# A transformer layer on eight cores: V of chunk 0 and the sums of V ahead of chunk 1's projections, with other weights in the merge of TensorE's work

## The diff under test

In the stream of projections V of chunk 0 comes before the `qk` steps of chunk 1, `vs` comes after the fifth pair of chunk 1 instead of after chunk 2's `qk`, and V of chunk 1 comes after chunk 1's `qk`. In `order()`, `vs` is ready after V of chunk 0, not of chunk 1. The constants of the merge have other values. What each step does is the same.

```diff
-RESHAPE = 240
+RESHAPE = 40
...
 def projection_steps():
-    out = []
-    for ps in (range(0, 4), range(4, 8)):
-        for c in range(2):
-            out += [("qk", p, c, w) for p in ps for w in range(2)]
-    out += [("v", tt, hf) for tt in range(8) for hf in range(2)]
+    out = [("qk", p, c, w) for c in range(1) for p in range(4) for w in range(2)]
+    out += [("qk", p, 0, w) for p in range(4, 8) for w in range(2)]
+    out += [("v", tt, hf) for tt in range(4) for hf in range(2)]
+    out += [("qk", p, 1, w) for p in range(4) for w in range(2)]
+    out += [("qk", 4, 1, w) for w in range(2)]
+    out += [("vs",)]
+    out += [("qk", p, 1, w) for p in range(5, 8) for w in range(2)]
+    out += [("v", tt, hf) for tt in range(4, 8) for hf in range(2)]
     for c in range(2, 4):
         out += [("qk", p, c, w) for p in range(NP) for w in range(2)]
-        out += [("vs",)] * (c == 2)
         out += [("v", tt, hf) for tt in range(4 * c, 4 * c + 4) for hf in range(2)]
...
-AHEAD, CAP = 250, 1000
-IDLE = {"ACT": 0.5, "DVE": 0.3, None: 0.0}
-WEIGHT = {"tail": 900, "value": 700, "score": 1000, "maximum": 800, "projection": 100}
+AHEAD, CAP = 750, 1250
+IDLE = {"ACT": 0.15, "DVE": 0.1, None: 0.0}
+WEIGHT = {"tail": 1100, "value": 100, "score": 200, "maximum": 200, "projection": -100}
...
         if k == "vs":
-            return max(got(("v", 7, 1)), got(("xs", 3)))
+            return max(got(("v", 3, 1)), got(("xs", 3)))
```

## The computation

```
x: 8 x 2048 x 1024, 16 heads of 64
q, k, v = x @ w_qkv.T, per head
a = clip(where(causal, q k^T / 8, -inf), -100, 100)
e = exp(a - max(a));  p = e / (sum(e) + 1e-6);  p = p + 1e-8;  p = p / sum(p)
x = layernorm(x + (p v) @ w_proj.T)
P = x @ U1                     # 1024 -> 256
H = gelu(P @ V1 + b1)          # 256 -> 4096, tanh form
Q = H @ U2                     # 4096 -> 256
x = layernorm(x + Q @ V2 + b2) # 256 -> 1024
```

## The kernel as it stood

| | |
|---|---|
| time, median of 3 runs | 914.88 us (914.71 to 917.95) |
| the profiled execution | 916.61 us, span of its slowest core 915.1 us |
| spans of the 8 cores | 906.4 to 915.1 us |
| TensorE (PE) busy | 828.3 us (91%) |
| VectorE (DVE) busy | 557.2 us (61%) |
| ScalarE (ACT) busy | 540.4 us (59%) |
| mean granted TensorE clock, slowest core | 0.978 |

### One profiled run, no edit

One profiled execution on the slowest core, in us unless ns is written; L12 is line 12 of the kernel. 1 busy time (PEld: TensorE's weight loads), 2 busy tenths in 40 slices (PEclk: granted clock), 3 DMA queues, 4 the chain that ended last, 5 costly groups with the idle time before them and its releaser, 6 DMA issues.

```text
span 915.1 us, 17546 instructions; the slowest of 8 cores (906.4 to 915.1 us)
## 1 busy us (share of the span) xinstructions
PE 828.3 (91%) x5728; PEld 314.2 (34%) x5728; DVE 557.2 (61%) x635; ACT 540.4 (59%) x762; POOL 142.6 (16%) x186
## 2 busy tenths in 40 slices
PE   3999999999999999999999989999988988888794
PEld 1444333433333333322323333222332323222483
DVE  2647555656676556766668775667776656751715
ACT  1332222466566656577767557778456787666676
POOL 4000000121001014310001530000540000320400
PEclk9999999999999999999999999999999999999997
DMA  8999550010000026001113301113201100503202
GB/s 132 168 173 116 58 91 3 2 25 1 2 1 1 2 50 182 1 1 47 47 47 140 91 2 47 47 66 139 74 1 47 48 1 1 186 1 100 85 2 93
DMA packets 9876, 53.05 MB, mean 58 GB/s; under 512 B 1216, under 2 KB 1216, under 8 KB 6720
## 3 DMA queue, kind: packets, MB, share of 16 engines
q0 software_dynamic: 2592, 17.83, 13.3%
q1 hardware_dynamic: 7200, 34.10, 11.3%
HBM read 61.36 MB, written 12.58 MB: 81 GB/s over the span
## 4 chain that ended last, share of the span: by engine, by line
PE 75%; DVE 8%; ACT 6%; issue 6%; DMA 4%; POOL 1%; DVEq 0%; SPq 0%; ACTq 0%; POOLq 0%
PE PU L552 13%; PE AVP L665 8%; PE PU L536 7%; PE PU L647 7%; PE PU L565 6%; PE AVP L670 5%; PE PU L720 5%; PE PU L651 5%; PE PU L733 4%; PE PU L683 3%; DMA xr<-xr 2%; ACT pt L1003 2%; PE PU L604 2%; PE PU L758 2%; DVE xr L926 2%
## 5 line engine op out<-in xcount | busy, mean ns | idle before, releaser
L1003 ACT ACTIVATE pt<-PU 128x1024 bf16<-128x1024 f32 (+1 forms) x320 | 282.0, 895 | 161.8 <-PE PU L651 152.4
L863 DVE TENSOR_REDUCE mxs<-PU 128x2 f32<-128x1024 f32 x192 | 234.5, 1225 | 146.5 <-PE PU L536 139.1
L1103 POOL TENSOR_SCALAR_AFFINE_SELECT pt<-pt 128x256 bf16<-128x256 bf16 x128 | 53.4, 419 | 590.6 <-ACT pt L1003 589.9
L552 PE MATMUL PU<-x_bf,wqk_bf 128*128 128x512 bf16 x512 | 121.0, 383 | 16.4 <-DMA wqk_bf<-wqk 15.1
L665 PE MATMUL AVP<-pt,v_all 128*64 128x512 bf16 (+3 forms) x640 | 118.8, 369 | 11.2 <-DVE q_all L898 5.0
L647 PE MATMUL PU<-q_all,k_all 64*128 64x512 bf16 (+3 forms) x640 | 115.2, 356 | 11.9 <-ACT pt L1003 4.5
L651 PE MATMUL PU<-negm,c 64*128 64x512 bf16 (+3 forms) x640 | 113.8, 349 | 0.0
L670 PE MATMUL AVP<-pt,ones 128*64 128x512 bf16 (+3 forms) x640 | 112.1, 351 | 0.0
L536 PE MATMUL PU<-k_all,q_all 64*128 64x512 bf16 (+3 forms) x576 | 97.6, 352 | 12.3 <-ACT pt L1003 4.8
L552 PEld LDWEIGHTS PU<-x_bf,wqk_bf 128*128 128x128 bf16 x512 | 46.3, 98 | 75.5 <-issue 26.1
L665 PEld LDWEIGHTS AVP<-pt,v_all 128*64 128x64 bf16 x640 | 36.1, 107 | 101.9 <-issue 94.7
(11 more groups left out here) (97 smaller groups left out, 885.7 us busy)
## 6 DMA issues: line engine op xcount, KB each, us to landing
w<-w SPq DMA_DIRECT2D x12, 1024.0 KB, 6.0
xr<-xr SPq DMA_DIRECT2D x16, 512.0 KB, 8.1
out<-xr SPq DMA_DIRECT2D x16, 512.0 KB, 2.7
x_bf<-xc POOLq DMA_DIRECT2D x4, 1024.0 KB, 41.1
wqk_bf<-wqk POOLq DMA_DIRECT2D x8, 512.0 KB, 25.0
w<-w POOLq DMA_DIRECT2D x1, 4096.0 KB, 97.8
k_all<-w SPq DMA_DIRECT2D x4, 1024.0 KB, 10.7
wv_bf<-wv POOLq DMA_DIRECT2D x2, 1024.0 KB, 46.4
```

Source lines behind the costliest of these rows:

```text
L552: mm = e.matmul(PU[:, lo:lo + 512], wqk_bf[:, o:o + 128], x_bf[:, 4096 * c + 512 * cc:4096 * c + 512 * cc + 512], start=(cc == 0), stop=(c ...
L863: e.reduce_max(partial(p)[:, :, ii, 2 + kc:3 + kc], both(s), axis=AX.X).then_inc(s_ud, 1)
L1003: e.activation(pt[n % NPT][:, :].rearrange("q (h w) -> q h w", h=2)[:, :, 0:w], both(s, w), AF.Exp).then_inc(s_ua, 1)
```

## Measured

The edit cost 1.7% of the run time.

The changed kernel takes 932.46 us (median) against 916.14 us of the kernel before in the same comparison: ratio 1.0174, 95% interval 1.0156 to 1.0191. It is 1.7% slower.

What follows compares the result with a forecast made beforehand. The prediction took TensorE as the bound, busy 828.3 of 915.1 us; minus 12 us of recovered idle time and plus 4 us of waiting for weights made net minus 8 us, so 907 us, range 889 to 928.

Steps and rivals of the forecast that it cites:

- The sums of V near 100 us, and ScalarE's load moves forward: Projections: sums of V come near 100 us, not 159.92, so attention moves under them and ScalarE's load spreads more evenly.
- A quarter of the 50 us idle between 183 and 824 us is recovered, minus 12 us: TensorE's idle time in some fourteen 46 us stretches, about 50 us: a quarter recovered, minus 12 us.
- V of chunk 0 waits for its weights, plus 4 us: Early projections: V's weights load behind all others and chunk 1's first four pairs no longer fill the wait, plus 4 us.
- The last stage, about 90 us, is the same work: After the last value step: about 90 us of unchanged work, with no term in the sum.
- The strongest other way is 200 more changes of shape, 20 us of TensorE, ending near 927 us: TensorE's merged list: some 200 more tile-shape changes, 20 us, plus the weights' wait, end near 927 us; slower 0.3.

## Looking back

### Why the prediction was wrong

The forecast was 907 us (889 to 928), faster by 8 us at even odds; the kernel became 1.7% slower, 932.46 against 916.14 us.

The main cause of the outcome that the runs show is the place that the new order leaves for chunk 3's projections. With values free early they come last: V is projected until 481.0 us in place of 336.5, and the tails of the first three chunks, whose buffers lie where the projections' are, start at 505 us in place of 358. In the changed kernel with one weight more, which brings chunk 3's projections forward, the time was 922.36 us (ratio 1.0067): ten of the sixteen lost microseconds came back. The lateness comes with the order and not with the constants: the new order with the old constants projects V until 501.9 us, the new constants with the old order until 346.9. What TensorE loses is idle time, not work: it is busy 4 us less than before, and behind 358 us it idles 78.7 us in place of 61.5.

The other six microseconds are not traced. The new constants alone, with the old order, take 936.21 us, 2.16% more than before; there too TensorE isn't busy for longer (822.8 us against 828.3) but idles while the tails run, 52.7 us against 28.0 between 358 and 732 us, and the attention ends 16.5 us later. With the new order, however, the same constants are a gain: 932.46 us with them, 971.28 without. How much of what is left is theirs, no run shows.

Point by point:

- **"The sums of V near 100 us, and ScalarE's load moves forward": right.** They came at 98.78 us (159.92 before), and ScalarE's busy time in the two stretches from 91 to 183 us rose from 28.4 to 51.4 us.
- **"A quarter of the 50 us idle between 183 and 824 us is recovered, minus 12 us": this step failed.** The idle time was sized right, 47 us by the windows. Of it, 7.7 us were recovered up to 458 us (14.5 to 6.8). Behind that it rose from 32.5 to 49.5 us. So in place of minus 12 us the idle time of these stretches grew by 9.4 us. The step took them as if only their load changed, but the merge gave every engine a new list with waits of its own. Whether early sums of V can be worth what was forecast isn't shown. With the new constants, the new order with chunk 3's projections brought forward took 922.36 us (ratio 1.0067) and the old order 936.21 us (ratio 1.0216), some 14 us, and the attention ended 12.3 us sooner (842.4 against 854.7); but the two differ in that extra weight as well. Without it the new order took ratio 1.0174, about 4 us less than the old, with intervals that touch; with the old constants it cost 6.0%.
- **"V of chunk 0 waits for its weights, plus 4 us": no such wait came.** Up to 91 us TensorE is busy 72.7 us in place of 74.8, 2 us less. But 1.5 us of this is one wait for a maximum that ends at 42.6 us, and 0.4 us the later arrival of the first weights of q and k (15.58 us in place of 15.14); V begins at 60.4 us after a wait of 0.4 us for an exponential.
- **"The last stage, about 90 us, is the same work", so nothing in the sum: this step failed too.** It is the same work, but it took 85.9 us in place of 76.9 (from the last value step to the end). Once the values are free early, value and score steps outrank the projections, and V is projected until 481 us in place of 336. The tails can't start before, because their buffers lie in the projections' place; chunk 2's ended beside the attention, and chunk 3's residual rows had to wait for its store, which held TensorE for 4.5 of the 9 us. With the projections of chunk 3 alone weighted sooner, chunk 2's tail ended 120 us earlier, the last stage took 77.7 us, and the kernel 922.36 us. This cost of ten microseconds the prediction put at nothing.
- **"The strongest other way is 200 more changes of shape, 20 us of TensorE, ending near 927 us": near the measured time by luck.** Counted in the two lists there are 830 changes in place of 852, and TensorE is busy 4 us less. The prediction saw in the constant only a price. It is also the merge's clock: in the old set 40 columns alone took 965.48 us (ratio 1.0561), and with the clock left at 240 and only the choice at 40, 926.23 us (ratio 1.0104). In the trace a change takes about 0.1 us (0.32 us from start to start across one, 0.24 within a shape); at 0.22 us for 512 columns that is near the 240 columns that the old set had. The Trainium skill, "TensorEngine Tiling (Array Packing)", section "Key Properties", says that changing the tiling mode drains TensorE; the trace fits that.

The parts don't add up. New order alone plus 6.0%, new constants alone plus 2.2%, both plus 1.7%. With the old constants the new order ends the attention at 746.6 us, and the tails of the first three chunks go on for 126 us with none of it beside them. Old constants with one number of the new set are worse than either set: the tail's lead alone 4.5%, the 40 columns alone 5.6%.

What stays open is which of the new constants makes the 2.16% with the old order. With the merge's clock put right they took 932.16 us, ratio 1.0162, which its interval doesn't part from 1.0216; with the tail's lead cut from 900 to 100 over the scores it took 941.45 us, ratio 1.0275. The flatter weights, the smaller bonus for an idle engine and the larger backlog that is allowed were not tried one by one.

A rival to every reading of a single constant was left untested. All ten other lists measured here were slower than the list before, by 0.7 to 6.0%. The old set may simply have been fitted to the old order, so that almost any new list costs something, whatever number made it.

### What to carry to other kernels

When a change renews the numbers of a scheduler that writes a whole program's order, the old profile tells what each instruction costs and little of the new order: look first for what the new order puts last, here projections that hold the buffers of the tails, and ask whether work is left to run beside it. A constant that is both a price and a clock is better two constants, the clock set from the trace: in the old set that took 965.48 us to 926.23, in the new set no gain was shown. Test such a set in parts, but don't add the parts up.

### What the runs showed of the hardware

A wait can cost twice. After TensorE had stood still for 3.09 us in the changed kernel, its matmul pairs started 0.40 to 0.43 us apart in place of 0.22 (start, us, engine, line, shape, count, idle before):

```profile
797.00 0.39 PE L649 MATMUL PU<-q_all,k_all 64*128 64x512 bf16 x2
797.22 0.38 PE L653 MATMUL PU<-negm,c 64*128 64x512 bf16 x2
...
804.65 0.64 PE L667 MATMUL AVP<-pt,v_all 128*64 128x512 bf16 x2 [3.09 <-DVE q_all L900]
805.05 0.66 PE L672 MATMUL AVP<-pt,ones 128*64 128x512 bf16 x2
805.48 0.66 PE L667 MATMUL AVP<-pt,v_all 128*64 128x512 bf16 x2
```

The granted clock was 1.00 from 795.7 to 801.5 us and 0.50 from 804.6 to 807.8, the lower of two levels. In longer windows it was 0.88 behind 732 us in the changed kernel (0.93 before), and 0.81 between 549 and 595 us in the old kernel with 40 columns, where TensorE was busy 34.28 of 46 us. The Trainium skill, "TensorE: Matmul & The Clock Gate", section "What's actually happening", tells of these two levels, 1.2 GHz for an idle engine and 2.4 GHz for a busy one; the spacing in the trace agrees.
